# Row groups, column strips and a new order of the first two tiles in a gated cross-attention kernel

## What was changed

1. Mask and start. The mask is loaded in two halves, the first behind the keys; `pack` rides in the keys' transfer. ScalarE subtracts one while it writes the high part, and the factor 10000/SCALE moves into the one-hot matrix `both`. DVE normalizes tile 0, and x and the queries of tile 0 are split by halves, in two banks each. DVE, not ScalarE, writes the values.
2. Row groups, tiles 0 and 1: the 32 rows of a head pair are contracted alone, four pairs in turn in four row groups and four banks; the maxima rows are laid out to match.
3. Tiles 2 and 3: `scores_for_max` takes two 256-column matmuls with queries and mask in one operand (`qm`, placed by DMA), in place of two of 512 columns.
4. Column strips: probabilities times values goes 32 tokens at a time, each to its own 32 PSUM partitions.
5. The order of tiles 0 and 1 on all engines, with the maxima of tile 1 ahead of the residuals of tile 0 on DVE, and warm-up matmuls (1 and 5) put in.

```diff
+                    if u >= PARTS:
...
+                        for side in range(SIDES):
+                            last = pe.matmul(out[:, side * T:(side + 1) * T], qm[:, u - PARTS, side, g, t * P:(t + 1) * P],
+                                             km[:, by_batch(u), g, side_heads(side), :].rearrange("p h k -> p (h k)"), start=True, stop=True)
...
+                    for keys, rows in ((km, qh), (km, ql), (kml, qh)):
+                        for r in range(PT):
+                            part = slice(r * PR, (r + 1) * PR)
+                            pe.matmul(fb[r][:, g * T:(g + 1) * T], keys[part, 0, g, 2 * r:2 * r + 2, :].rearrange("p h k -> p (h k)"),
+                                      rows[part, g, :], start=False, stop=False)
...
+            def strips(a, j, t, v):
+                for q in range(PT):
+                    part = slice(q * PR, (q + 1) * PR)
+                    last = pe.matmul(sc[t][part, j * 2 * VW:(j + 1) * 2 * VW], pT[:, a % 2, j, t * P + q * PR:t * P + (q + 1) * PR],
+                                     v, start=True, stop=True)
+                return last
...
-                        last = pe.matmul(sc[t][:, j * 2 * VW:(j + 1) * 2 * VW], pT[:, a % 2, j, t * P:(t + 1) * P], v, start=True, stop=True)
+                        last = strips(a, j, t, v)
...
             queries(0, 0, 1)
+            keep_warm(my, 1)
+            first_scores_for_max()
             batch_values()
-            scores_for_max(0, 0, 1, 2, 3)
-            first_scores(0, 0, 1)
+            first_bias(0, 0, 1, 2, 3)
+            turn_x(1)
+            first_scores(0, 0)
             turn_max(0)
-            first_scores(0, 2)
-            first_maxima(0, 0, 1)
-            turn_x(1)
-            first_scores(0, 3)
-            first_maxima(0, 2, 3)
+            first_scores(0, 1)
+            first_maxima(0)
             queries(1, 0, 1)
-            first_values(0, 0, 0, 1, 2, 3)
-            scores_for_max(1, 0, 1)
+            first_values(0, 0, 1, 2, 3)
+            scores_for_max(1, 0, 1, 2, 3)
             turn_x(2)
-            scores_for_max(1, 2, 3)
-            first_values(0, 1, 0, 1, 2, 3)
+            keep_warm(my, 5)
+            first_bias(1, 0, 1, 2, 3)
+            turn_max(1)
+            turn_x1(0)
             first_scores(1, 0, 1)
-            turn_max(1)
-            first_scores(1, 2, 3)
-            first_maxima(1, 0, 1, 2, 3)
-            first_values(1, 0, 0, 1)
-            turn_x1(0)
-            queries(2, 0)
-            first_values(1, 0, 2, 3)
-            queries(2, 1)
-            first_values(1, 1, 0, 1)
+            first_maxima(1)
             gate(0, 0)
             gate(0, 1)
-            for i in range(0, FT, 2):
-                hidden_base(0, i)
+            hidden_base(0, 0)
+            hidden_base(0, 2)
+            queries(2, 0, 1)
             turn_lowrank(0)
-            first_values(1, 1, 2, 3)
+            hidden_base(0, 4)
+            first_values(1, 0, 1)
+            hidden_base(0, 6)
+            first_values(1, 2, 3)
             first_hidden(0)
...
             split_queries(0)
             maxima(0, 0, 1, 2, 3)
...
+            values_out()
+            split_x(1)
             statistics_x(2)
-            split_x(1)
+            maxima(1, 0, 1, 2, 3)
             split_queries(1)
-            mask_bias(later_cols)
-            maxima(1, 0, 1)
+            attended(0)
             split_x(2)
-            maxima(1, 2, 3)
-            first_attended(0)
-            first_attended(1)
-            bias_low(1, later_cols)
             split_x1(0)
...
-            split_queries(2)
-            routing(0)
+            routing(0)
+            bias_low(1)
+            output_bias()
+            split_queries(2)
             attended(1)
```

More of the change, by code:

```diff
@@ L198, in build @@
         stat2, aggr2, x1b_done = (Events(sem(n), NT) for n in ("stat2", "aggr2", "x1b_done"))
[L199 to L200 removed]
+        var2, rstd2, shift2 = Events(sem("var2"), 2), Events(sem("rstd2")), Events(sem("shift2"))
         x1n_done = Events(sem("x1n_done"), NT)
@@ L219, in smax_ps, with x_ps, q_ps @@
             return (fb[i] if u == 1 or u == 0 and i >= KT else sc[i % KT])[:, :]
+        def x_ps(n, k):
+            return fb[0][:, 0:T] if n == 0 and k == 1 else mx[:, k * T:(k + 1) * T]
+        def q_ps(n, g):
+            return fb[1][:, 0:T] if n == 0 and g == 1 else mx[:, g * T:(g + 1) * T]
         def by_batch(u):
@@ L225, in cols, with side_rows, mask_rows, side_heads @@
             return slice(u * T, (u + 1) * T) if t is None else slice(u * T + t * P, u * T + (t + 1) * P)
-        early_cols, later_cols = slice(0, PARTS * T), slice(PARTS * T, U * T)
+        def side_rows(side):
+            return slice(side * SK, (side + 1) * SK)
+        def mask_rows(side):
+            return side_rows(1 - side)
+        def side_heads(side):
+            return slice(side * SH, (side + 1) * SH)
         block = ctx.enter_context(nc.Block())
@@ L236, in copy, with stack_keys @@
                 return sp.dma_start(dst.bitcast(F32), src.bitcast(F32))
-            def stack_keys():
-                for s in range(TERMS):
+            def stack_keys(*terms):
+                for s in terms:
                     if s == 0:
@@ L259, in store, with load_mask, place_mask, place_queries @@
                 sp.dma_start(y[f, :, :].rearrange("(p t) d -> p t d", t=NT)[:, t, :], x1[:, f, t, :]).then_inc(y_out, DMA)
+            def load_mask(b):
+                part = slice(b * PARTS * T, (b + 1) * PARTS * T)
+                sp.dma_start(bt[:, part], maskT[:, part]).then_inc(m_in[b], DMA)
+            def place_mask():
+                sp.wait_ge(bT_hi, 2)
+                for side in range(SIDES):
+                    for u in range(PARTS, U):
+                        src = bT[0:SK, cols(u)].unsqueeze(1).to_broadcast([SK, KT, T])
+                        copy(qm[mask_rows(side), u - PARTS, side, :, :], src).then_inc(mask_in, DMA)
+            def place_queries(u):
+                qh_done.wait(sp, u)
+                for side in range(SIDES):
+                    copy(qm[side_rows(side), u - PARTS, side, :, :], qh[side_rows(side), :, :]).then_inc(qm_in.sem, DMA)
             load_x(0)
             sp.dma_start(wq_raw[:, :, :], wqT.rearrange("p (k n) -> p k n", k=KT)).then_inc(q_in, DMA)
-            sp.dma_start(bt[:, :], maskT).then_inc(m_in, DMA)
             sp.dma_start(kb_raw[:, :], kbundle).then_inc(k_in, DMA)
-            sp.dma_start(packed[:, :], pack).then_inc(pack_in, DMA)
+            load_mask(0)
             load_x(1)
@@ L403, in _, with hot_heads, stacked_heads, mask_one_hot @@
         def _(act):
-            def one_hot_heads():
-                act.wait_ge(ident_done, 1)
+            def hot_heads():
+                act.wait_ge(own_done, 1)
+                heads = own[:, :].unsqueeze(2).to_broadcast([P, 2 * KT, SK])
+                act.activation(hot[:, :, :, :].rearrange("p g h k -> p (g h) k"), heads, ACT.Copy).then_inc(one_hot, 1)
+            def stacked_heads():
                 heads = ident[MROW:STK, MROW:STK].unsqueeze(2).to_broadcast([H, H, SK])
                 act.activation(kbd[MROW:STK, :, :, :].rearrange("p j h k -> p (j h) k"), heads, ACT.Copy).then_inc(one_hot, 1)
-                act.wait_ge(clear_done, 1)
-                act.activation(hot[MROW:STK, :, :], heads, ACT.Copy).then_inc(one_hot, 1)
+            def mask_one_hot():
+                act.wait_ge(both_done, 1)
+                act.wait_ge(km_done, KT * NB)
+                for side in range(SIDES):
+                    r, h = mask_rows(side), side_heads(side)
+                    act.activation(km[r, NB - 1, :, h, :], both[r, 0, :].unsqueeze(1).unsqueeze(1).to_broadcast([SK, KT, SH, SK]),
+                                   ACT.Copy).then_inc(km_one, 1)
             def keys_high(t):
-                act.wait_ge(pack_in, DMA)
+                act.wait_ge(k_in, DMA)
                 act.wait_ge(k_full, t + 1)
@@ L419, in queries_weight_high, with bias_high @@
                 act.activation(wq[:, 0, :, :], wq_raw[:, :, :], ACT.Copy).then_inc(wq_hi, 1)
-            def bias_high(i, part):
-                act.wait_ge(bt_done, i + 1)
-                act.activation(bT[0:SK, part], bt[:, part], ACT.Copy).then_inc(bT_hi, 1)
+            def bias_high(b):
+                act.wait_ge(m_in[b], DMA)
+                part = slice(b * PARTS * T, (b + 1) * PARTS * T)
+                act.activation(bT[0:SK, part], bt[:, part], ACT.Identity, bias=minus[0:SK, 0:1]).then_inc(bT_hi, 1)
             def tanh_gates():
-                act.wait_ge(pack_in, DMA)
+                act.wait_ge(k_in, DMA)
                 act.activation(tg, tg, ACT.Tanh).then_inc(tanh_done, 1)
[L429 to L437, removed]
             def gate_weight_high():
-                act.wait_ge(pack_in, DMA)
+                act.wait_ge(k_in, DMA)
                 act.activation(gA[:, :, 0, :], g_raw, ACT.Copy).then_inc(gA_hi, 1)
```

(135 more changed lines are left out.)

262 lines of the change are left out of this document (137 added, 125 removed).

## The computation

```python
B, S, SK, D, H, HD, F, E, R = 16, 512, 64, 256, 16, 16, 1024, 8, 4
def xattn(xq, ctx, mask):                 # per batch: 512 queries, 64 keys
    q, k, v = heads(xq @ Wq.T + bq), heads(ctx @ Wk.T + bk), heads(ctx @ Wv.T + bv)
    s = einsum('bhqd,bhkd->bhqk', q / sqrt(HD), k) + ((1 - mask) * -10000)[:, None]
    return merge(softmax(s) @ v)
def ffn(x):                               # top-1 routing over 8 low-rank experts
    top1 = argmax(softmax(x @ gate_W.T + gate_b))
    base = x @ wi_W.T + wi_b
    for i in range(E):
        out += (top1 == i) * (relu(base + (x @ A[i].T) @ B[i].T) @ wo_W.T + wo_b)
    return out
x = x + tanh(g_xattn) * xattn(layernorm(x), ctx, mask)
y = x + tanh(g_ffn) * ffn(layernorm(x))
```

## Where the time went without the edit

| | |
|---|---|
| median of 3 | 120.94 us (120.62 to 594.92) |
| profiled execution | 120.83 us, span 119.1 us on the slowest core |
| PE busy | 111.1 us (93%), 827 matmuls |
| DVE, ACT, POOL busy | 62.3, 53.1, 40.7 us |
| chain that ended last | PE 64%, DVE 15%, ACT 6%, DMA 6% |
| `bt<-maskT`, wait on the chain | 6% |
| DMA | 8.06 MB, mean 68 GB/s |

### Its profile

One profiled execution on the slowest core, in us unless ns is written; L12 is line 12 of the kernel. 1 busy time (PEld: TensorE's weight loads), 2 busy tenths in 40 slices (PEclk: granted clock), 3 DMA queues, 4 the chain that ended last, 5 costly groups with the idle time before them and its releaser, 6 DMA issues.

```text
span 119.1 us, 2199 instructions; the slowest of 8 cores (117.3 to 119.1 us)
## 1 busy us (share of the span) xinstructions
PE 111.1 (93%) x827; PEld 103.8 (87%) x827; DVE 62.3 (52%) x181; ACT 53.1 (45%) x98; POOL 40.7 (34%) x80
## 2 busy tenths in 40 slices
PE   4958999999997999999999999999999998999991
PEld 3737879999987988889899999899999998899990
DVE  3318385249941397986813088766223915823311
ACT  7636285987187503473943222547522252024200
POOL 6524939219779990623500003500000152000000
PEclk9996799999999999999999999999999999999999
DMA  3999978200021144200100024411010000110011
GB/s 92 172 287 362 229 156 240 116 0 3 11 55 40 37 97 102 66 0 6 44 0 0 6 55 100 110 43 44 0 50 0 0 0 24 29 44 0 0 44 44
DMA packets 5964, 8.06 MB, mean 68 GB/s; under 512 B 1055, under 2 KB 4512, under 8 KB 5826
## 3 DMA queue, kind: packets, MB, share of 16 engines
q1 hardware_dynamic: 5954, 7.93, 25.0%
HBM read 4.91 MB, written 1.05 MB: 50 GB/s over the span
## 4 chain that ended last, share of the span: by engine, by line
PE 64%; DVE 15%; ACT 6%; DMA 6%; issue 3%; POOL 2%; SPq 1%; ACTq 0%; POOLq 0%; DVEq 0%
DMA bt<-maskT 6%; PE fb L823 5%; PE fb L796 5%; PE fb L825 5%; PE fb L824 5%; PE fb L797 5%; PE fb L798 5%; PE sc L747 4%; PE sc L736 3%; PE fb L805 3%; PE mx L632 2%; PE sc L657 2%; PE sc L659 2%; DVE sc L1010 2%; PE mx L633 2%
## 5 line engine op out<-in xcount | busy, mean ns | idle before, releaser
L1075 DVE SCALAR_TENSOR_TENSOR hl<-fb,hh 128x512 fp32r<-128x512 f32 x16 | 11.0, 686 | 16.2 <-ACT hh L523 16.2
L823 PE MATMUL fb<-wo,hh 128*128 128x256 f32 x64 | 18.7, 292 | 0.4 <-DVE hl L1075 0.4
L523 ACT ACTIVATE hh<-fb 128x512 fp32r<-128x512 f32 x16 | 9.5, 596 | 20.6 <-PE fb L805 20.6
L796 PE MATMUL fb<-x1h,wi 128*128 128x256 f32 x64 | 18.5, 288 | 0.0
L825 PE MATMUL fb<-wo,hl 128*128 128x256 f32 x64 | 18.0, 281 | 0.0
L824 PE MATMUL fb<-wo,hh 128*128 128x256 f32 x64 | 18.0, 281 | 0.0
L797 PE MATMUL fb<-x1l,wi 128*128 128x256 f32 x64 | 18.0, 281 | 0.0
L798 PE MATMUL fb<-x1h,wi 128*128 128x256 f32 x64 | 17.9, 280 | 0.0
L343 POOL TENSOR_TENSOR ve<-mv,eps 128x2 f32<-128x2 f32 x3 | 0.6, 200 | 36.5 <-DVE mv L1038 36.5
L823 PEld LDWEIGHTS fb<-wo,hh 128*128 128x128 f32 x64 | 12.0, 188 | 0.8 <-DVE hl L1075 0.6
L824 PEld LDWEIGHTS fb<-wo,hh 128*128 128x128 f32 x64 | 12.1, 189 | 0.1
(11 more groups left out here) (146 smaller groups left out, 272.1 us busy)
## 6 DMA issues: line engine op xcount, KB each, us to landing
xt<-x SPq DMA_DIRECT2D x4, 256.0 KB, 8.5
wi_raw<-wiT SPq DMA_DIRECT2D x2, 512.0 KB, 8.7
wo_raw<-woT SPq DMA_DIRECT2D x1, 1024.0 KB, 14.8
qs<-qh SPq DMA_DIRECT2D x16, 64.0 KB, 2.0
y<-x SPq DMA_DIRECT2D x8, 128.0 KB, 1.7
qs<-ql SPq DMA_DIRECT2D x8, 64.0 KB, 2.0
lb_raw<-lowT SPq DMA_DIRECT2D x1, 392.0 KB
kb_raw<-kbundle SPq DMA_DIRECT2D x1, 384.0 KB, 6.9
```

The costliest lines, as they stand in the source:

```text
L523: act.activation(hh[:, 2 * i:2 * i + 2, :], pairs_of(fb[i]), ACT.Relu).then_inc(hh_done.sem, 1)
L796: pe.matmul(out, wi[:, 0, k, c], x1h[:, f % 2, k, :], start=k == 0, stop=False)
L823: pe.matmul(o, hh[:, i, c], wo[:, i, 0, :], start=i == 0, stop=False)
L1075: dve.scalar_tensor_tensor(hl[:, 2 * i:2 * i + 2, :], pairs_of(fb[i]), 0.0, hh[:, 2 * i:2 * i + 2, :].bitcast(F32), ALU.max, ALU.subtract) ...
```

## Expected

TensorE was taken to bound the kernel, with load waits at the start and a DVE, POOL and ScalarE chain in the first two tiles; 1.0 + 1.8 + 1.2 + 0.8 + 1.7 = 6.5 us, 120.9 to 114.4 us, range 110.5 to 118.8.

## Timing with the edit

The edit saved 3.9% of the run time.

The changed kernel took 116.06 us (median of 3, 115.88 to 116.18) against 120.94 us: a ratio of 0.961, with a 95% interval of 0.957 to 0.965. The forecast was 114.4 us. On the machine of the experiments further down, pairs of cores that run kernels with the changed start show a granted clock of 0.81, which lengthens whole times there (123.18 us for the changed kernel, 120.81 for the one before), so the experiments are compared by the spans of the cores whose mean clock was above 0.9 (called cores with full clock, though short stretches at 1.2 GHz are left in them).

The account below looks back on a forecast made before the run.

Parts of the forecast that it names:

- TensorE bounds the kernel after about 46 us: TensorE is 93% busy and hardly waits from about 46 us on, so time there falls by what leaves its queue.
- The strips: Probabilities times values, steady part: four 32-column loads may overlap in place of one 128-column load; a quarter of 6.8 us, 1.7 us.
- The forecast's way to the other side: Strips do not overlap, four matmuls cost twice what one did, 13.6 us are added; ends near 129 us.
- The strips of tiles 0 and 1: Probabilities times values ahead of the steady part: only the 64 of 128 matmuls in the steady part were counted.
- Queries and mask in one operand: Eight score tiles for the maximum, steady part: two 256-column matmuls replace two of 512 columns, saving 1.8 us.
- The row groups: 48 products and 16 maxima matmuls, 7.5 us, may run four at a time; the chain absorbs most; 1.2 us.
- The start: Before the first projection: keys load first, mask arithmetic leaves the path, projection released by halves; 1.0 us.
- the earlier routing: First two tiles: routing of tile 0 ahead of its neighbour's queries gives another 0.8 us.

## Afterwards

### Why the prediction came close in time and missed in its terms

The main cause of the gain is the column strips. Spans here are medians of the cores whose mean granted clock was above 0.9, and the changed kernel's is from its own second run beside the experiments. A head pair's probabilities times values, for 128 tokens, cost 0.106 us as one matmul with a 128-column weight load; as four matmuls of 32 columns it costs 0.70 / 16 = 0.044 us. With strips put into the kernel before as the only edit, they spanned 114.9 us instead of 118.2 (3.3 us, time ratio 0.981). With the strips taken out of the changed kernel they spanned 121.8 us instead of 113.9 (7.9 us). Everything else together brought 1.0 us on top of the strips (114.9 to 113.9), and cost 3.6 us without them (118.2 to 121.8).

- That TensorE bounds the kernel after about 46 us held in the main: all of the gain lies behind tile 0's first low-rank matmul in its feed-forward part, at 44.4 us in both kernels, and the stretch from there on fell from 73.2 to 68.5 us. That is 4.7 of the 5.8 us of matmul time that left it (4.0 by strips, 1.8 by narrower scores); the rest became waits.
- The strips were forecast to bring 1.7 us, a quarter of the 6.8 us of such matmuls in the steady part. This term was mis-sized. The gate's matmuls with 80 columns take 0.11 us each as well, so the 34 columns do not set the 0.106 us, and four loads of 32 columns with their matmuls overlap so well that 59% goes, 4.0 us; 3.3 us of it reached the end (from the low-rank matmul on, 72.5 us without strips in tiles 2 and 3 and 69.2 with them, both without strips in tiles 0 and 1). The Trainium skill, "TensorEngine Tiling (Array Packing)", Key Properties, says that different tiles can load weights and multiply in parallel; by 64 strips in 0.70 us the trace agrees. The forecast's way to the other side, strips that do not overlap (129 us, 129.7 by its own terms), did not come.
- The strips of tiles 0 and 1 were left out of the sum as absorbed. In the old order that is so (nothing gained before 44 us). In the new order taking out these alone cost 5.1 us. On one core looked at in both, about 2.0 us are the longer matmuls of tile 1 and 3.4 us are clock: TensorE is at 1.2 GHz where they run and stays there longer, at 0.50 from 45 to 50 us, where the changed kernel has 1.00.
- Queries and mask in one operand, for the maximum scores of tiles 2 and 3, were forecast at 1.8 us, and the matmuls did shrink by that. With the two wide matmuls put back alone, the cores spanned 0.6 us more. The step that failed is to let every matmul that leaves TensorE's queue count in full. TensorE now waits for DVE, whose reductions of the score tiles take 0.64 us each (0.6 us of waits, 0.2 with the wide matmuls), and for ScalarE's normalized rows of tile 1 (0.5 us, none with them). On some cores it also waits up to 1.4 us for the stacked queries of tile 2, around which eight more copies stand in the DMA queue, but the cores without this wait gain no more than 0.5 us from the narrow matmuls either.
- The row groups were forecast at 1.2 us. Four products do run in the time of one (0.12 against 0.47 us for the four), yet with the products of tiles 0 and 1 contracted 128 rows deep again the cores spanned 113.8 us, against 113.9. The forecast let about a fifth through and left the rest to the chain of the other engines. What takes their lead on four of six cores is one step of that chain: with the row groups the gate comes 2.1 us earlier, and the last step of tile 0's routing on DVE, 0.36 us without them, then falls beside two subtractions on GpSimd and takes 2.55 us. On the other two TensorE ran at 1.2 GHz for about 7 us ahead of that step. The 16 maxima matmuls in row groups were not put back.
- The start was forecast at 1.0 us and the earlier routing at 0.8. The queries do start 1.9 us earlier and the gate 4.6 us earlier, but the first low-rank matmul only 0.1 us. The failed step is to carry a lead of the front to the end. About 4.1 of the 4.6 us are matmuls that the new order moved behind the gate (tile 2's queries and most of tile 1's values). Between gate and low-rank matmul TensorE then waits 2.0 us for the routing or runs at 1.2 GHz, and has this work and two hidden tiles still to do. Where it waits, the last step of the routing took the 2.55 us named above; it took 1.18 us in the kernel before. By how much each of these takes part was not tried.

So the terms other than strips were forecast at 4.8 us and brought 1.0, and the strips at 1.7 and brought 3.3 by themselves. The two errors went against each other, and the sum of 6.5 us stood beside a measured 4.9: that the time came so near is in good part luck.

### What to carry to other kernels

Where few columns stream past a full 128-column weight (here 34, in fp32) and the matmul takes as long as one with more columns, try the load in 32-column strips, each with its own 32 output partitions. Before adding up gains in an early stage, find the point at which both orders have the same work behind them and compare its time: a lead that a later wait takes back is worth nothing, and one that only moves work to later was none. Look too at what else runs beside the steps that come earlier: one step of 0.36 us on DVE became 2.55 us beside GpSimd. Before counting a shorter matmul in full, compare it with what the engine that reads its result takes for one tile (here 0.64 us). A matmul saved behind an idle stretch can be worth more than its time (5.1 us for 4.0 in tiles 0 and 1), as a stretch at half the clock grew with the longer matmuls here.

### What the runs showed of the hardware

- After 109 of tile 0's 128 strips, in 1.1 us, comes a gap of 0.4 to 2.5 us by core, in which TensorE waits for nothing that the profile shows. It stands only in the changed start, where these strips run at 20 us, just behind the weight transfers: on core 5 the DMA share was 0.98 from 18 to 19 us, 0.22 from 20 to 21 and nothing from 22 to 24, so no transfer runs beside most of the gap. It stands on none of the eight cores of the kernel before with the same strips, where they start later. With the products 128 rows deep the strips come about 2 us later, and the gap was 0 to 1.2 us; in the changed kernel run again, the one core whose strips started at 22.1 us had none. That instructions arrive too late there would fit, but is only argued.
- The last step of tile 0's routing, a product of two tensors in SBUF, took 2.55 us on DVE, about as long as two subtractions ran on GpSimd (2.48 us). On the slowest core it started 0.79 us into the same two subtractions and took 0.70 us, and they took 2.62. With the products 128 rows deep it ran ahead of them and took 0.36 us. Timeline of core 3 of the changed kernel:

```profile
37.45 2.48 POOL L358 TENSOR_TENSOR wo<-wo_raw,wo 128x512 fp32r<-128x512 f32 x2
37.60 2.55 DVE L1141 TENSOR_TENSOR uc<-u,um 128x192 fp32r<-128x192 f32 x1
```

  The Trainium skill, "SBUF — State Buffer", Who interferes with whom, says that a DVE instruction with two SBUF inputs contends with a GpSimd one that reads SBUF. This trace agrees that the two stretch each other; which of them gave way changed from core to core.
- Pairs of cores (0 and 1, 2 and 3, and so on) showed a granted clock of 0.81 from about 12 us on, and spanned 120.7 us where the others spanned 113.9. Windows of such a core, in the changed kernel run again:

```profile
8.00:11.00 3.00, 2.97 (x22) 1.00 1.03 324
11.00:13.00 2.00, 1.99 (x8) 0.93 1.04 258
13.00:25.00 12.00, 9.79 (x190) 0.81 0.70 162
60.00:80.00 20.00, 19.95 (x260) 0.81 0.24 54
```

  This happened in all six executions of it there, in none of three in the first measurement, and in none of four of the kernel before with strips. In one of 13 executions of the kernel before, cores 4 and 5 had a mean clock of 0.927 and spanned 121.8 and 122.4 us, which may be the same for a part of the run; no trace shows it. The changed start is what the affected kernels have in common; it was not undone alone, so this stays open. The Trainium skill, "TensorE: Matmul & The Clock Gate", Seeing it yourself, gives 13/16 of full speed for a whole die once three of its cores run dense matmuls. The level agrees with the 0.81 here; the extent does not, since two of a die's four cores kept full clock in many executions.
